# A graph-attention layer: the order of sums and turns on TensorE, and of adding and picking on VectorE

**Profiler page.** The page is one execution under the profiler, slowest core; times in us unless marked ns, Lnnn a source line. Parts: engine busy times, 40 slices in busy tenths (PEclk is TensorE's granted clock), DMA queues, the critical chain, the costliest instruction groups (busy, mean ns, idle before and its releaser), DMA issues.

```text
span 2231.6 us, 39812 instructions
## 1 busy us (share of the span) xinstructions
PE 1735.2 (78%) x10651; PEld 1582.2 (71%) x10651; DVE 1219.9 (55%) x3802; ACT 648.0 (29%) x1133; POOL 1608.6 (72%) x1686
## 2 busy tenths in 40 slices
PE   1278888878878878787887887878878888788775
PEld 0167777767768767777786776877868778677674
DVE  5855455465564555556546555555554555555553
ACT  2242133233232232223323233232332322322322
POOL 3477777777777777777777777777777777777770
PEclk9967566585676667657557566666666656776575
DMA  5422222222222222222222222222222222222210
GB/s 148 138 39 48 43 46 46 46 49 46 43 47 46 45 47 48 45 46 45 46 45 50 46 45 47 46 48 46 45 46 48 48 45 44 48 48 48 43 41 9
DMA packets 320997, 111.16 MB, mean 50 GB/s; under 512 B 263515, under 2 KB 292470, under 8 KB 320850
## 3 DMA queue, kind: packets, MB, share of 16 engines
q1 hardware_dynamic: 259442, 49.85, 11.7%
q0 software_dynamic: 53248, 54.63, 10.9%
q10 hardware_dynamic: 8160, 5.33, 0.9%
HBM read 96.66 MB, written 13.01 MB: 49 GB/s over the span
## 4 chain that ended last, share of the span: by engine, by line
POOL 55%; issue 22%; PE 12%; DVE 7%; ACT 1%; ACTq 1%; DMA 1%; POOLq 1%; DVEq 0%
POOL z L1098 55%; PE bank L741 3%; PE bank L752 3%; PE bank L723 2%; ACT node_room L1223 1%; PE bank L588 1%; DVE prod L936 1%; DMA z<-table,idx 1%; DVE acc L929 1%; DVE acc L424 1%; ACTq L264 0%; DVE stat L418 0%; PE bank L604 0%; PE bank L599 0%; PE bank L707 0%
## 5 line engine op out<-in xcount | busy, mean ns | idle before, releaser
L1098 POOL DMA_INDIRECT z<-table,idx x1664 | 1577.2, 948 | 512.6 <-issue 503.8
L741 PE MATMUL bank<-uwin,zT 97*128 (+1 forms) x3328 | 540.3, 330 | 0.3
L741 PEld LDWEIGHTS bank<-uwin,zT 97*128 97x128 f32 x3328 | 520.3, 246 | 5.7 <-issue 1.8
L752 PEld LDWEIGHTS bank<-wmat,z 128*97 128x97 f32 x3328 | 461.2, 234 | 61.6 <-issue 46.7
L752 PE MATMUL bank<-wmat,z 128*97 128x64 f32 x3328 | 465.1, 315 | 49.4 <-DVE wmat L920 33.8
L723 PE MATMUL bank<-ident,z 128*97 128x128 f32 x1664 | 344.8, 374 | 103.4 <-DMA z<-table,idx 94.4
L723 PEld LDWEIGHTS bank<-ident,z 128*97 128x97 f32 x1664 | 296.1, 240 | 117.8 <-DMA z<-table,idx 101.1
L929 DVE TENSOR_TENSOR acc<-acc,bank 97x64 f32 x832 | 184.9, 222 | 347.2 <-PE bank L752 230.9
L847 ACT ACTIVATE zT<-bank 97x512 f32<-97x512 f32 x416 | 240.7, 596 | 198.9 <-PE bank L723 190.0
L844 ACT ACTIVATE uwin<-bank 97x192 f32<-97x192 f32 x208 | 68.0, 327 | 724.0 <-PE bank L707 722.2
L936 DVE TENSOR_TENSOR prod<-bank,picks 128x512 f32<-128x512 f32 x208 | 143.8, 691 | 164.0 <-PE bank L741 164.0
(11 more groups left out here) (158 smaller groups left out, 1337.6 us busy)
## 6 DMA issues: line engine op xcount, KB each, us to landing
z<-table,idx POOLq DMA_INDIRECT x1664
z<-in_edge_attr SPq DMA_DIRECT2D x207, 128.0 KB, 2.6
hb<-h_rows SPq DMA_DIRECT2D x50, 62.5 KB
xb<-in_x SPq DMA_DIRECT2D x50, 62.5 KB
out<-stat SPq DMA_DIRECT2D x50, 62.5 KB
acc<-in_x SPq DMA_DIRECT2D x4, 700.0 KB
h_rows<-acc SPq DMA_DIRECT2D x4, 700.0 KB
table<-acc SPq DMA_DIRECT2D x4, 700.0 KB
```

The costliest lines, as they stand in the source:

```text
L741: last = nc.tensor.matmul(sc_ps[b % SB][:, t * H * W:(t + 1) * H * W], zT[:, b % 2, t * T:(t + 1) * T], cut[w], start=True, stop=True)
L752: last = nc.tensor.matmul(ag_ps[b % AB][0:Z, w * H * W:(w + 1) * H * W], z[:, par * K + b * BT + t, :], wmat[:, b % 2, t * H * W:(t + 1) * ...
L1098: pool.indirect_dma_start(z[:, par * K + k, 0:C], None, table, bass.IndirectOffsetOnAxis(ap=idx[:, par, k:k + 1], axis=0))\
```

**Timings so far.**

| what | value |
|---|---|
| time, median of 3 runs | 2231.04 us (2230.65 to 2232.09) |
| profiled execution: time / span | 2233.57 / 2231.6 us |
| TensorE (PE) busy | 1735.2 us (78%), granted clock 0.67 |
| GpSimd (POOL) busy | 1608.6 us (72%) |
| VectorE (DVE) busy | 1219.9 us (55%) |
| ScalarE (ACT) busy | 648.0 us (29%) |
| gathers, line L1098 | 1577.2 us busy, 512.6 us idle before them, 503.8 of it issue |

**Computes.**

```python
qi = q[tgt]
kj = k[src] + e                      # e = edge_attr @ We
vj = v[src] + e
alpha = jnp.sum(qi * kj, axis=-1) / math.sqrt(C)
amax = jax.ops.segment_max(alpha, tgt, num_segments=n)
ex = jnp.exp(alpha - amax[tgt])
den = jax.ops.segment_sum(ex, tgt, num_segments=n)
a = ex / (den[tgt] + 1e-08)
agg = jax.ops.segment_sum(a[:, :, None] * vj, tgt, num_segments=n)
```

**Change tried.** On the streamed path TensorE takes the batch's sums (of the chunk before) ahead of the wait for the gathered rows and the turns; before, they came after the turns. VectorE adds the sums into `acc` ahead of `dve_pick`; before, after it. No instruction is added or removed.

```diff
                 for b in range(NB):
                     if not streamed or b or not sums:
                         pe_nodes(pe, c, b, v)
+                    if sums and streamed:
+                        pe_sums(pe, c - 1, 1 - par, b)
                     pe_turns(pe, c, par, half, b)
-                    if sums:
+                    if sums and not streamed:
                         pe_sums(pe, c - 1, 1 - par, b)
                     if b + 1 < NB:
                         v = windows(ENG.PE, keys[:, par, :], b + 1, 1 if span else PB)
...
                         dve.wait_ge(scan_done, c)
                         nc.vector.memset(spare[:, :], 0.0)
                         v = windows(ENG.DVE, keys_b[:, :], b)
-                    dve_pick(own, pick_of(b), rel[:, par, :], b)
                     if sums and streamed:
                         dve_add(dve, c - 1, b, v)
+                    dve_pick(own, pick_of(b), rel[:, par, :], b)
                     dve_scores(dve, own, c, par, half, b)
                     if sums and not streamed:
                         dve_add(dve, c - 1, b, v)
```

**Outcome.** Slower: a run takes 4.7% more time than it did.

The changed kernel takes 2331.73 us (2323.09 to 2356.66), the kernel before 2231.32 in the same comparison: a ratio of 1.0468, 95% interval 1.041 to 1.0526, or 100.4 us more. The profiled execution took 2323.09 us, with a span of 2321.1.

What follows compares the result with a forecast made beforehand. The prediction took GpSimd's gathers to bound the kernel: nothing gained mid-run, 2.5 us off the end, the first batch's added turns just absorbed by TensorE's slack. Predicted 2229 us, range 2224 to 2248.

Steps and rivals of the forecast that it cites:

- the gathers bound the kernel before: Whole run: GpSimd's gathers start every 1.253 us, 40.1 us per chunk, and wait only 3.4 us for TensorE's sums.
- TensorE had 1.8 us to spare per chunk: TensorE's loop: it waits 94.4 us in all for gathered rows, about 1.8 us per chunk.
- the sums hidden in the last wait bring 2.5 us at the end: End of the run: sums move into TensorE's last wait for rows, saving 2.56 us less a little, counted as 2.5.
- the first batch's turns, now behind the sums, add 1.2 to 2 us to the loop: Each chunk's first batch: sums wait for VectorE's weights, turns no longer fill that wait and lengthen TensorE's loop, 1.2 to 2 us.
- I expect it to stay just inside the gathers' 40.1 us: TensorE's loop per chunk: with the turns added it still fits the gathers' 40.1 us; the last chunk's wait takes up lag.
- The strongest way to the other side: Turns add 2.0 us per chunk, idle lowers TensorE's clock, TensorE binds at about 40.5 us: about 2250 us; slower overall 0.35.
- the wait for ScalarE's copies: End of the run: scores wait for ScalarE's copy of the turned rows, which sums used to cover; a little off the gain.

**Why the prediction was wrong.**

**The main cause.** The change makes TensorE's own loop longer, and above all it makes TensorE's full clock come back later in each chunk; the loop of TensorE and VectorE then runs slower than the gathers and bounds the kernel, 2331.7 us against 2231.3. With every second gather left out, so that GpSimd doesn't bind, the loop of the old order ends at 2132.9 us and that of the new at 2344.2. Of these 211 us some 86 may be put down to the longer loop alone, as an estimate: chunks whose second batch was slow in both orders took 40.05 us against 41.63 and 42.3 against 44.3, 1.8 more on average, in 48 chunks. The rest goes with the clock: 9 of 48 chunks ran their whole second batch at 1.2 GHz in the old order (a slow second batch), 40 in the new. The full kernels show the same, 16 chunks and 35. That the clock is a cause and no mere companion is shown by adding work: with useless transposes in the first batch's wait, and nothing else altered, the changed kernel took 2253.9 us instead of 2331.7, with 20 such chunks.

**That the gathers bound the kernel before: right.** They started every 1.253 us and waited 3.4 us in all. With half of them left out the kernel was 98 us faster.

**That TensorE had 1.8 us to spare per chunk: right.** It was read from 94.4 us of waits for rows, and with half the gathers the kernel was 98 us faster. That the two agree so closely is in part luck, as the slow second batches also fell, from 16 to 9.

**That the sums hidden in the last wait bring 2.5 us at the end: right in size.** With the change in all but the first batch of a chunk, the last scores began 1.95 us after the last turns instead of 4.37, and the kernel took 2228.4 us against 2232.0 beside it (ratio 0.9979). The changed kernel had nothing of it: TensorE waits 1.8 us for rows in the whole run, so no such wait is left at its end.

**That the first batch's turns, now behind the sums, add 1.2 to 2 us to the loop: right.** In like chunks the first scores come 1.4 us later after the scan (12.03 us against 10.59), and 1.8 where the weights come last (14.74 against 12.91). The new order in the first batch alone costs nothing, 2232.8 us: with half the gathers it costs 24.5 us, which fits into the 98 us of slack.

**"I expect it to stay just inside the gathers' 40.1 us": this step failed.** Its sum counted the clock as unchanged. The loop went from 38.1 to 42.6 us per chunk (both with half the gathers), 4.5 us more, where I had allowed at most 2.0. The strongest way to the other side, which I gave, did name the lower clock and a TensorE that binds, but priced it at 0.4 us over the gathers' pace, 2250 us; the changed kernel's chunks took 41.9 us, 1.8 over it. By its own terms, 40.1 less 1.8 of slack and 2.0 of turns more is 40.3 us, so only 0.2 us per chunk was left for the clock. No row carried that number, and the range, up to 2248, ended below even that 2250.

**What the prediction left out of a chunk's time: the later batches.** It named the wait for ScalarE's copies only at the end of the run. But in every batch the scores now wait for these copies, which the sums used to cover: at the full clock a middle batch takes 4.87 us instead of about 4.6 (both with half the gathers). In the last batch the sums wait some 1.5 us for VectorE's add, now ahead of the turns, and all that follows runs at the lower clock: from the end of the third scores to the end of the last it is 10.1 us instead of 7.5, in chunks that had the full clock from their second batch until then. Changed alone, with half the gathers, TensorE's later batches and VectorE's order cost 54 us, more than the first batch's 24.5; the slack hid them too.

**The clock, as far as the runs show it.** In the changed kernel TensorE idles 1.2 or 4 us ahead of the first sums. With the wait filled by useless transposes, the granted clock of the first batch was 0.64 instead of 0.50 in the chunks compared, and of the two batches after it 1.00. The Trainium skill says of this in "TensorE: Matmul & The Clock Gate" (Part 1: The HAM clock gate): "the default state is throttled, and activity releases the throttle." The kernel with the filled wait agrees in its direction, 78 us for work of no use; where a chunk keeps some idle time ahead of its sums, it mostly stays slow, at about 44 us. But unbroken work didn't always bring the clock back soon. In the chunk of the kernel before whose scan starts at 1108 us, turns and sums follow one another without idle, and yet the clock stayed at 0.50 through 17.8 us of work (busy 7.80 of 7.80 us from 1114.2, then 10.00 of 10.00). So an idle wait is not needed for a slow second batch. What the filled wait shows is that in the changed kernel the idle makes such batches more frequent.

**What stays open.** The first batch alone in the new order has the same idle time, 122.2 us of waits for the weights against 121.6 in the changed kernel, and keeps its clock (8 slow second batches of 48 as it is, 1 with half the gathers). Only with the rest of the change does it lose it. Which of the later batches' small delays does this, or whether VectorE's order does, which no run changed alone, and why the clock comes back in one chunk and not in the next, no run here shows.

**What to carry to other kernels.**

An engine's slack behind the bounding engine is one account from which every part of a change draws: each half of this change cost nothing that could be measured, and both together 4.7%. Before work is moved out of TensorE's wait, look at what clock the work behind it runs at; work in a wait can bring the full clock back sooner, and here that was worth more than the work's own time. To see how much slack there is, take away part of the bounding engine's work: with every second gather left out the old order was 98 us faster, and the new one no faster at all, as it had overdrawn its slack.

**What the runs showed of the hardware that was not expected.**

- TensorE stayed at 1.2 GHz through long unbroken work. In the changed kernel it was busy for 11.00 of 11.00 us from 1240 to 1251 us at a granted clock of 0.50, after 9.01 of 10.20 us at the same clock. In the kernel before it was busy for 17.8 of 17.8 us from 1114.2 to 1132 us, also at 0.50.
- Eight transposes per chunk that nothing reads made the changed kernel 78 us faster, though the profile counts 2 us of work for them in each chunk.
- Costs did not add. With every second gather left out, the new order in the first batch alone cost 24.5 us, the rest of the change alone 54 us, and both together 211 us.
